# A four-layer graph network on one core: index lookups moved beside the first gather, layer 2 spread over hops 1 to 3 and continued from SBUF, result rows finished before hop 5

## What was changed

The 196 lookups of source rows, which stood ahead of hop 1's gathers, are now issued among them, three macros ahead. D2 of the first 45 macros goes to hop 1, behind D1. Macros 45 to 66 and 67 to 97 become DF in hops 2 and 3: a DF leaves its x3 in SBUF, and 11 places later D3F and DOF read it there, so x3 of these macros is neither stored nor loaded. In hop 4, D3 and DOS of the first 45 macros share one load. Hop 5 has no dense job left, so its scatters no longer wait for dense result rows; a scatter follows its gather by 25 macros where it was 28. The list of jobs takes a number of dense jobs ahead of the first group from a table, and DF jobs stand at least three places apart. The ring of stored rows (xst) has six buffers where it had four; x3 of the edges goes to the table of x1.

```diff
+    def rows_from(self, name, j, ring, owner, step):
+
+        self.source[name, j] = (ring, owner)
+        self.readers.setdefault((name, ring, owner), []).append((step, j))
...
-D2_SPLIT, D3_SPLIT, OUT_SPLIT = 49, 28, 60
-SCATTER_LAG = 28
+D2_SPLIT, DF_SPLIT, OUT_SPLIT = 45, 67, 45
+SCATTER_LAG = 25
 OWN_SUMS = (2, 4)
-DEPTH, AHEAD_OF_POST = 16, 9
+DEPTH, AHEAD_OF_POST, FOLLOW, APART = 16, 9, 11, 3
+LEAD, SECOND = {1: 68, 2: 6, 3: 6, 4: 28, 5: 0}, {1: 9, 2: 4, 3: 4, 4: 8, 5: 0}
...
-XIN, OWN, XST, GST, S8, G4 = 10, 4, 4, 3, 4, 2
+XIN, OWN, XST, GST, S8, G4 = 10, 4, 6, 3, 4, 2
...
-HIDDEN = ("D1", "D2", "P1", "P3")
-T_LAG = {kind: 2 for kind in ("D1", "D2", "D3") + EDGE_KINDS}
+HIDDEN = ("D1", "D2", "DF", "P1", "P3")
+RESULT = ("DO", "DOF", "DOS")
+T_LAG = {kind: 2 for kind in ("D1", "D2", "DF", "D3", "D3F") + EDGE_KINDS}
...
-E_LAG = {kind: Y_LAG[kind] + 1 for kind in HIDDEN + ("D3",)}
-A_LAG = {"D1": E_LAG["D1"] + 1, "D2": E_LAG["D2"] + 1, "DO": 2, **{p: Y_LAG[p] + 1 for p in ("P2", "P4", "P5")}}
+E_LAG = {kind: Y_LAG[kind] + 1 for kind in HIDDEN + ("D3", "D3F")}
+A_LAG = {**{kind: E_LAG[kind] + 1 for kind in ("D1", "D2", "DF")}, **{kind: 2 for kind in RESULT}, **{p: Y_LAG[p] + 1 for p in ("P2", "P4", "P5")}}
...
-HALVES = {"D1": 2, "P1": 2, "D2": 1, "P3": 1}
+HALVES = {"D1": 2, "P1": 2, "D2": 1, "DF": 1, "P3": 1}
...
-def window_jobs(k, dense, ahead=0):
-
-    out, carried, at = [], [], 0
-    spans = [GROUPS[g] for g in range(len(GROUPS) - 2)] + [5, 5]
-    spans[0] += ahead
-    if k == 5:
-        spans = [1, 1] + [0] * (len(GROUPS) - 2)
+def window_jobs(k, dense):
+
+    out, rest, carried = list(dense[:LEAD[k]]), dense[LEAD[k]:], []
+    at = SECOND[k]
+    spans = [0] + [max(GROUPS[g - 1], 6) for g in range(1, len(GROUPS))]
     for g, size in enumerate(GROUPS):
-        upto = round(len(dense) * sum(spans[:g + 1]) / sum(spans))
-        between = (in_blocks if k == 5 else mixed_evenly)(carried, dense[at:upto])
-        at = upto
+        upto = at + round((len(rest) - at) * sum(spans[:g + 1]) / sum(spans)) if g else at
+        between = mixed_evenly(carried, rest[0 if g == 0 else done:upto])
+        done = upto
         after = between[-AHEAD_OF_POST:]
         out += between[:len(between) - len(after)] + [("G", g)] + after + [("-", 0)] * (AHEAD_OF_POST - len(after))
         carried = [(f"P{k}", c) for c in range(GROUP_AT[g], GROUP_AT[g + 1])]
-    return out + carried
+    return with_followers(out + carried)
+
+
+def with_followers(jobs):
+
+    out, pending, todo, last = [], [], list(jobs), -APART
+    while todo or pending:
+        if pending and pending[0][0] <= len(out):
+            c = pending.pop(0)[1]
+            out += [("D3F", c), ("DOF", c)]
+        elif todo and (todo[0][0] != "DF" or len(out) - last >= APART):
+            if todo[0][0] == "DF":
+                last = len(out)
+                pending.append((last + FOLLOW, todo[0][1]))
+            out.append(todo.pop(0))
+        else:
+            out.append(("-", 0))
+    return out
...
-    dense = {1: [("D1", c) for c in nodes],
-             2: [("D2", c) for c in nodes[:D2_SPLIT]],
-             3: [("D2", c) for c in nodes[D2_SPLIT:]] + [(kind, c) for c in nodes[:D3_SPLIT] for kind in ("D3", "DO")],
-             4: [(kind, c) for c in nodes[D3_SPLIT:OUT_SPLIT] for kind in ("D3", "DO")]
-             + [("D3", c) for c in nodes[OUT_SPLIT:]],
-             5: [("DO", c) for c in nodes[OUT_SPLIT:]]}
+    dense = {1: [("D1", c) for c in nodes] + [("D2", c) for c in nodes[:D2_SPLIT]],
+             2: [("DF", c) for c in nodes[D2_SPLIT:DF_SPLIT]],
+             3: [("DF", c) for c in nodes[DF_SPLIT:]],
+             4: [(kind, c) for c in nodes[:OUT_SPLIT] for kind in ("D3", "DOS")]
+             + [("D3", c) for c in nodes[OUT_SPLIT:D2_SPLIT]],
+             5: [("DO", c) for c in nodes[OUT_SPLIT:D2_SPLIT]]}
...
-        jobs = window_jobs(k, dense[k], 160 if k == 1 else 0)
+        jobs = window_jobs(k, dense[k])
+        for j, (kind, c) in enumerate(jobs):
+            if kind == "DOS":
+                plan.rows_from(name, j, "xin", jobs.index(("D3", c)), "aw")
+            elif kind in ("D3F", "DOF"):
+                plan.rows_from(name, j, "xst", jobs.index(("DF", c)), "t" if kind == "D3F" else "aw")
...
                      q=norm, r=norm, l1=norm, l=norm, n=norm)
         rings = [("gat", 4, {post: MR}), ("s8in", S8, per(post)),
-                 ("xin", XIN, per("D1", "D2", "D3", "DO", "P2", "P4", "P5")),
-                 ("xst", XST, per(*X_STORE_LAG), N_LAG)]
+                 ("xin", XIN, per("D1", "D2", "DF", "D3", "DO", "P2", "P4", "P5")),
+                 ("xst", XST, per(*X_STORE_LAG, "DF", DF=0), N_LAG)]
...
-        table = {n: dram(f"table_{n}", (NODE_ROWS + SLOTS, ROW)) for n in ("x1", "g2", "x2", "g3", "x3", "g5")}
+        table = {n: dram(f"table_{n}", (NODE_ROWS + SLOTS, ROW)) for n in ("x1", "g2", "x2", "g3", "g5")}
+        table["x3"] = table["x1"]
+        dense_x3 = dram("dense_x3", (D2_SPLIT * MACRO, ROW))
...
                     wait(eng, S[step], plan.seen(name, step, jo))
+                also_read(eng, name, ring, jo)
+
+        def also_read(eng, name, ring, j):
+
+            for step, reader in plan.readers.get((name, ring, j), ()):
+                wait(eng, S[step], plan.seen(name, step, reader))
+
+        def rows_in(eng, name, j):
+
+            ring, owner = plan.source.get((name, j), ("xin", j))
+            if ring == "xst":
+                wait(eng, S["n"], plan.seen(name, "n", owner))
+                return xrows(plan.slot(name, "xst", owner))
+            filled(eng, name, "xin", owner)
+            return rows132(plan.slot(name, "xin", owner))
...
+                        if k == 1 and kind == "D2":
+                            made = jobs.index(("D1", c))
+                            wait(sp, R["xst"][plan.slot(name, "xst", made)], plan.full(name, "xst", made))
                         emptied(sp, name, "xin", j)
                         s = plan.slot(name, "xin", j)
-                        sp.dma_start(rows132(s), rows_of(table[SOURCE[kind]], c * MACRO)).then_inc(R["xin"][s], 16)
+                        rows = dense_x3 if SOURCE[kind] == "x3" else table[SOURCE[kind]]
+                        sp.dma_start(rows132(s), rows_of(rows, c * MACRO)).then_inc(R["xin"][s], 16)
...
-                        sp.dma_start(rows_of(table[X_OF[kind]], c * MACRO + (NODE_ROWS if kind in EDGE_KINDS else 0)),
-                                     xrows(s)).then_inc(R["xst"][s], 16)
+                        to = rows_of(dense_x3, c * MACRO) if kind == "D2" else rows_of(
+                            table[X_OF[kind]], c * MACRO + (NODE_ROWS if kind in EDGE_KINDS else 0))
+                        sp.dma_start(to, xrows(s)).then_inc(R["xst"][s], 16)
...
-            for c in range(EDGE_MACROS):
+
+            def look_up(c):
                 if c >= 4:
                     pool.wait_ge(look[c % 4], 16 * MR * (c // 4))
                 for t in range(MR * c, MR * c + MR):
                     nc.gpsimd.indirect_dma_start(out=src_row[:, t:t + 1], out_offset=None, in_=node_map,
                                                  in_offset=at_row(src_i, t)).then_inc(look[c % 4], 16)
-            for i in range(4):
-                pool.wait_ge(look[i], 16 * MR * len(range(i, EDGE_MACROS, 4)))
...
-                    if c == 0:
-                        settle_kind(pool, name, "n", "DO")
-                        stored(pool, name, "xst")
...
                 def slot(at):
                     for c in at(0):
+                        if k == 1:
+                            for ahead in range(c and c + 3, min(c + 4, EDGE_MACROS)):
+                                look_up(ahead)
+                            pool.wait_ge(look[c % 4], 16 * MR * (c // 4 + 1))
                         gather(c)
...
-                        filled(pe, name, "xin", j)
+                        source = rows_in(pe, name, j)
                         for u in range(MR):
-                            last = turn(bank[:, P * u:P * u + P], rows132(plan.slot(name, "xin", j))[:, u, 0:P],
-                                        ident[:])
+                            last = turn(bank[:, P * u:P * u + P], source[:, u, 0:P], ident[:])
...
+                    if old is not None:
+                        also_read(dve, name, ring, old)
```

More of the change, by code:

```diff
@@ L40, in __init__ @@
         self.ring_size, self.ring_total, self.ring_at, self.ring_old = {}, {}, {}, {}
-        self.use = {}
+        self.use, self.source, self.readers = {}, {}, {}
     def stage(self, name, jobs, steps, rings=(), lags=None):
@@ L48, in done_in_order @@
         def done_in_order(per, behind):
-            turn = [(j + behind.get(kind, 0), j) for j, (kind, c) in enumerate(jobs) if per.get(kind, 0)]
+            turn = [(j + behind.get(kind, 0), j) for j, (kind, c) in enumerate(jobs) if kind in per]
             return [j for slot, j in sorted(turn)]
@@ L139 @@
```

(37 more changed lines are left out.)

## The program it belongs to

```python
edge_index = jnp.stack([src, dst])
x = _layernorm(x + _L0_gnn_ref(x, edge_attr_128, src, dst, ...))   # (2x + sum of x[src] + edge_attr) -> two linear layers
x = _layernorm(x + _L1_gnn_ref(x, edge_index, ...))   # two attention layers with self loops, 128 -> 256 -> 128
x = _layernorm(x + _L2_gnn_ref(x, edge_index, ...))   # two attention layers with self loops, 128 -> 128 -> 128
x = _layernorm(x + _L3_gnn_ref(x, edge_index, ...))   # one attention layer, four heads, no self loops
# an attention layer, with h = x @ W and softmax over the edges of one destination:
#   out[dst] = sum over edges of alpha * h[src], plus b
```

## Where the time went without the edit

| | us |
|---|---|
| median of 3 runs | 3435.56 (3434.84 to 3437.67) |
| profiled execution, its own time | 3432.26 |
| profiled execution, span | 3430.5 |

### Its profile

The page is one execution under the profiler, slowest core; times in us unless marked ns, Lnnn a source line. Parts: engine busy times, 40 slices in busy tenths (PEclk is TensorE's granted clock), DMA queues, the critical chain, the costliest instruction groups (busy, mean ns, idle before and its releaser), DMA issues.

```text
span 3430.5 us, 51701 instructions
## 1 busy us (share of the span) xinstructions
PE 2370.6 (69%) x15196; PEld 1940.9 (57%) x15196; DVE 2166.2 (63%) x4696; ACT 1722.1 (50%) x4382; POOL 2095.5 (61%) x1992
## 2 busy tenths in 40 slices
PE   0898999979990799955888389675477981233353
PEld 0666666657770577744777267554477981232343
DVE  2677777766770666544999377775577765833364
ACT  0355555536770577734776289664366652522241
POOL 5577777776777777027781377501777006877776
PEclk9999999989995899977999699997799995555565
DMA  4577777747561576435997389875699974722220
GB/s 42 152 194 189 185 195 190 185 124 159 207 206 26 179 213 208 147 101 180 313 301 244 114 282 314 293 241 175 218 329 303 308 253 125 244 73 76 74 84 28
DMA packets 462947, 640.84 MB, mean 187 GB/s; under 512 B 115986, under 2 KB 205556, under 8 KB 462670
## 3 DMA queue, kind: packets, MB, share of 16 engines
q1 hardware_dynamic: 399182, 534.65, 48.6%
q0 software_dynamic: 63488, 102.89, 13.0%
HBM read 359.59 MB, written 281.22 MB: 187 GB/s over the span
## 4 chain that ended last, share of the span: by engine, by line
POOL 24%; PE 23%; DVE 17%; issue 16%; ACT 9%; DMA 8%; SPq 3%; DVEq 0%; POOLq 0%; ACTq 0%
POOL gat L935 13%; POOL src_row L918 6%; PE psum L1130 5%; PE psum L1115 5%; DVE xst L1765 5%; PE psum L1098 4%; POOL out L948 4%; DMA own<-table_g 3%; ACT hT L1400 3%; DVE ss L1756 3%; PE psum L1097 2%; DMA own<-table_x 2%; PE psum L1134 1%; ACT lnv L1359 1%; SPq L653 1%
## 5 line engine op out<-in xcount | busy, mean ns | idle before, releaser
L935 POOL DMA_INDIRECT gat<-table_g,src_row x588 | 657.3, 1118 | 190.9 <-issue 176.5
L1130 PEld LDWEIGHTS psum<-w2r,hT 128*128 128x128 f32 x3528 | 445.4, 193 | 120.0 <-issue 116.7
L1098 PE MATMUL psum<-sel,gat 128*128 128x128 f32 x1960 | 362.3, 311 | 201.6 <-issue 97.6
L935 POOL DMA_INDIRECT gat<-table_x,src_row x392 | 419.2, 1069 | 134.6 <-issue 117.7
L1508 ACT ACTIVATE hT<-psum,bcol 128x512 f32<-128x512 f32 x441 | 302.3, 688 | 332.0 <-PE psum L1115 315.8
L1130 PE MATMUL psum<-w2r,hT 128*128 128x132 f32 x3528 | 451.3, 279 | 1.1 <-ACT hT L1508 1.1
L1115 PE MATMUL psum<-xT,w 128*128 128x512 f32 x882 | 436.5, 604 | 2.5 <-ACT xT L1493 1.9
L1098 PEld LDWEIGHTS psum<-sel,gat 128*128 128x128 f32 x1960 | 307.8, 222 | 226.3 <-issue 205.5
L1440 ACT ACTIVATE sq<-yr 128x512 f32<-128x512 f32 x441 | 276.7, 632 | 281.9 <-DVE yr L1916 277.8
L1841 DVE TENSOR_REDUCE ss<-sq 128x4 f32<-128x512 f32 x441 | 296.3, 677 | 80.7 <-ACT sq L1440 77.2
L1461 ACT COPY gst<-psum 128x528 f32<-128x528 f32 x392 | 232.7, 596 | 142.5 <-PE psum L1130 82.2
(11 more groups left out here) (358 smaller groups left out, 5418.3 us busy)
## 6 DMA issues: line engine op xcount, KB each, us to landing
xin<-table_x SPq DMA_DIRECT2D x539, 264.0 KB, 4.0
table_x<-xst SPq DMA_DIRECT2D x441, 264.0 KB
table_g<-gst SPq DMA_DIRECT2D x392, 264.0 KB
own<-table_x SPq DMA_DIRECT2D x98, 264.0 KB, 3.9
own<-table_g SPq DMA_DIRECT2D x98, 264.0 KB, 4.7
xin<-in_x SPq DMA_DIRECT2D x97, 256.0 KB, 3.8
out<-xst SPq DMA_DIRECT2D x97, 256.0 KB
sel<-sel_d SPq DMA_DIRECT2D x245, 64.0 KB
```

The source lines that it names most:

```text
L935: nc.gpsimd.indirect_dma_start(out=gat[:, gm(c) + u, :], out_offset=None, in_=table[GATHER[k]], in_offset=at_row(src_row, MR * c + u)).the ...
L1098: last = mm(o, gat[:, gm(c) + u, 0:P], chosen[:, u, :], start=k not in OWN_SUMS, stop=True)
L1130: last = mm(o, a, W2R[layer[kind]][:, half, :], start=half == 0, stop=half == nh - 1)
```

## Forecast, written ahead of the run

Before hop 5 no single engine was taken as the bound; in hop 5 GpSimd issues almost without pause. Stage and hops: 769 + 800 + 385 + 395 + 430 + 561 = 3340, about 3342 us timed, range 3280 to 3405.

## Measured

Run time went down by 4.3%.

The changed kernel takes 3286.3 us (3282.1 to 3288.5 over 4 runs) against 3435.2 us: a ratio of 0.9565, with a 95% interval of 0.9548 to 0.9581. That is 149 us less, inside the predicted range and near its lower end; 3342 us were forecast.

What follows compares the result with a forecast made beforehand.

Steps and rivals of the forecast that it cites:

- Hop 1, forecast 800: Hop 1: 748 us, less 100 for TensorE's wait, plus 130 for 45 layer-2 macros and some 20 for mixing, about 800.
- rougher mixing: Hop 1: some 20 us added to the hop's time for jobs being mixed more roughly.
- Hop 2, forecast 385: Hop 2: 25 us off, to 385, from fewer transfers shortening waits for rows and less layer-2 work.
- fewer transfers and less dense work shorten hops 2 to 4: Hops 2 to 4: some 55 MB of 640 and a net 45 layer-2 macros go; 25, 58 and 36 us off.
- saved transfers: Hops 2 to 4: 53 stores and 151 loads of 264 KB vanish, which should shorten the waits for rows.
- Hop 3, forecast 395: Hop 3: 58 us off, to 395, with fewer transfers shortening waits for rows while the DMA engines are busy.
- Hop 4, forecast 430: Hop 4: 36 us off, to 430, from fewer transfers and a longer lead.
- The longer lead: Hop 4: dense jobs ahead of the first group cover its first gathers; no separate size given.
- Hop 5, forecast 561: Hop 5: 93 GpSimd instructions at the start fall from 1.55 to 1.3 us each, 23 us less, to 561.
- The way to lose: Hops 2 to 4 not shortened because followers add waits, hop 1 taking 130 more: about 3540 us; slower 0.07.

## Review

### Why the prediction was right, and where its terms were not

**The main cause.** Hop 1 had room for a layer's work, and the change filled it. Before, TensorE stood still for 104 us there, waiting for the first gathers behind all 196 lookups. After, the lookups run beside the gathers and 45 layer-2 macros occupy TensorE for 97 us more (723 against 626 us busy), in a hop that became 7 us shorter. The later hops no longer carry that work, and hops 3 to 5 shrink by 58, 61 and 20 us. With the lookups alone put back ahead of the gathers, TensorE's wait returned as 107 us in one piece and the kernel took 3390 instead of 3286 us: 103 of the 149 us depend on this part. With the lookups alone moved in the kernel before, the time fell by only 37 us, to 3397. Neither half gives the gain alone: 37 us for the lookups, some 44 for all the rest, 149 together. In all four kernels hop 1 is TensorE's busy time, plus its wait for the groups, plus 17 or 18 us: 626 + 104 before, 723 + 0 after, 728 + 107 with the lookups put back, 629 + 68 with the lookups alone moved.

**Hop 1, forecast 800, measured 741: the term that was mis-sized.** The prediction took 100 us off for the wait, added 130 for 45 macros at 2.9 us of TensorE each, a mean over layer-2 and edge macros of hop 2, and 20 for rougher mixing. A layer-2 macro cost 97 / 45 = 2.2 us. The mean was too high because it mixed two kinds: with hop 2 bare of dense work, its 49 edge macros alone kept TensorE busy for 179 us, 3.7 each. The mixing added no idle time: outside the long wait TensorE idled 18 us in this hop before, and 17 us after. The 100 us also were read as a gain of the lookups themselves. The run with the lookups alone moved shows a hop 1 of 714 us, 34 less: GpSimd's last gather ends at 1368 us before, at 1370 there and at 1362 in the changed kernel, and with the lookups alone moved the hop ended 109 us behind it. The gain needed the dense work.

**Hop 2, forecast 385, measured 410: wrong.** The step "fewer transfers and less dense work shorten hops 2 to 4" does not hold here. GpSimd issues its gathers without a pause for some 295 us from the start of the hop, and the hop ended 111 us behind them before the change and 112 after it. With the saved transfers put back it took only 5 us more, and the change took only 7 us of busy time from TensorE and from VectorE there. Without any dense job it still took 376 us, so the forecast left 9 us for 22 macros that cost 34 us there; the same macros cost 116 us in hop 3. The forecast named no engine as the bound of hop 2, though its GpSimd row could have been read as a chain of its own: 234 us busy and about 0.3 us between two of its 200 instructions, together some 294.

**Hop 3, forecast 395, measured 395: right number, wrong reason.** The argument was the DMA share of 0.76. With every saved transfer put back, the share rose from 0.63 to 0.78 and the traffic from 194 to 251 GB/s, and the hop took 9 of the 58 us back. The hop also lost a net 18 layer-2 macros and gained 3 pairs of a layer-3 projection (D3) and a result job (a D3 and a result job each take one macro's x3), and dense work has a price there: a macro with its three dense jobs (layer 2, projection, result) cost 5.3 us when 22 more were put into this hop. That makes less dense work the likely cause of the other 49 us; how they divide between it, the copies that moved from VectorE to ScalarE with the projections that read x3 in SBUF (D3F), and the new order was not measured.

On the choice of what to relieve, the Trainium skill's "Perfetto Trace Analysis", section "Identifying the Most-Contended Engine", says that for DMA occupancy misleads and HBM utilization should be used. The runs here agree on the first half: a DMA share that rose from 0.63 to 0.78 cost 9 us of 395. They cannot show the second half, since the bytes moved per second rose along with the share.

**Hop 4, forecast 430, measured 405.** The longer lead, 28 dense jobs ahead of the first group, was named and is right: cut to 7 jobs, it cost 25 us, and TensorE waited 31 us in one piece. The saved transfers were named too and were worth 6 us. The largest part was left out of the argument: 25 fewer D3 jobs. Put back, they cost 50 us. If these three add up, they come to 81, and the hop gave 61; the 13 result jobs that it gained stand against that, unmeasured.

**Hop 5, forecast 561, measured 564: right.** The step was that GpSimd's instructions in the first 144 us of the hop get shorter once 38 dense result macros no longer run there. They take 144 / 112 = 1.29 us each where they took 1.55, and 1.3 was forecast. Putting the 38 macros back, and the scatter distance of 25 in place of 28, were not tried by themselves.

**The way to lose.** Waits of the jobs that read x3 in SBUF were feared in hops 2 to 4. TensorE's waits for such rows were small, 9 us in hop 2 and 7.5 us in hop 3 of the changed kernel (total us, times, longest us):

```profile
PE psum L1148 <- DVE xst L1913: 9.1, 5, 3.7
```

```profile
PE psum L1148 <- DVE xst L1913: 7.5, 5, 3.2
```

Hop 2 did not shorten; without any dense work it already takes 376 of its 410 us, and whether such waits are part of the other 34 was not measured. Hops 3 and 4 gave 119 us. The span came out 60 us below the forecast sum of 3340: 59 in hop 1, 25 in hop 4 and 3 in the stage of layer 0 on one side, 25 in hop 2 and 3 in hop 5 on the other. Part of this is luck: had hop 2 shortened as forecast too, the time would have been about 3261 us, below the range.

### What to carry to other kernels

In a kernel of stages with a barrier between them, price a job by the stage it stands in: here the same 22 macros cost 34 us in a stage paced by gathers and 116 us in the next. A long wait in a stage is best read as room: removing it alone gained 37 us of 104, while filling it as well let the stage take on 97 us of TensorE work and end 7 us sooner, and the stages that gave work away gained the rest. Before crediting saved transfers, put them back alone: with DMA shares of 0.74 to 0.86 again in hops 2 to 4, the kernel lost only 14 of its 149 us.
